# A causal convolution of four taps computed from one projection and added up by VectorE, with a new order of instructions at the end of a delta rule and in the first units of a soft mixture

## What was changed

- F's convolution: TensorE projects once (four matmuls of 256 columns). ScalarE writes u as the last tap times the projection plus the bias, and VectorE adds the other three taps from PSUM with shifts of 1, 2 and 3 tokens, three operations for each half of the channels. G's convolution stays as it was.
- Loads: conv_b, bg, forget and the taps by column come in one transfer on ScalarE's queue; the rows of taps, which only G still needs, go behind the other loads, and GpSimd multiplies them later.
- Order in the recurrence: F's gate projection stands ahead of the forget gate; three of F's four forget matmul groups stand before the turn of G; select(2), the normalisation of the third piece and the splits of an expert's weights (staging.low) are moved.
- Order at the delta rule's end: level_up(G, 4) before the statistics of F's new x, and these in two parts around level_down(G, 5); G's second values, states and second scores before the maxima of unit 0; the statistics of G's x before unit 0.
- First units: the shift of G's normalised x goes from VectorE to ScalarE; slot_logits(1, 1) stands before token_logits(1).

```diff
-        cb, bg, fb = sb("cb", 2, HC), sb("bg", 4, HC), sb("fb", 2, HC)
+        columns = sb("columns", 8 + 2 * TAPS, HC)
+        cb, bg, fb, cw = columns[:, 0:2], columns[:, 2:6], columns[:, 6:8], columns[:, 8:]
...
-        F.fg_bank, G.fg_bank = (banks[3], banks[0], banks[1], banks[2]), (banks[7], banks[6], banks[1], banks[6])
+        F.fg_bank, G.fg_bank = (banks[7], banks[1], banks[2], banks[7]), (banks[7], banks[6], banks[1], banks[6])
...
-        loads = [(cb[:, :], A["conv_b"]), (bg[:, :], A["bgl"]), (wg[:, :], A["Wgl"]), (wi[:, 0:HID], A["Wi"][:, 0:HID]), (wo[:, :], A["Wol"])]
+        loads = [(wg[:, :], A["Wgl"]), (wo[:, :], A["Wol"])]
...
                 sync.dma_start(wi[:, HID:], A["Wi"][:, HID:]).then_inc(wi_in, 16)
-                for c in range(2):
-                    at = slice(c * TAPS * HC, (c + 1) * TAPS * HC)
-                    sync.dma_start(taps[:, at], A["conv_rows"][:, at]).then_inc(taps_in[c], 16)
                 sync.dma_start(tile3(X[:, STEP:]), A["x"][STEP:, :].rearrange("(t p) d -> p t d", p=P)).then_inc(x_in[2], 16)
-                sync.dma_start(fb[:, :], A["forget"]).then_inc(fb_in, 16)
+                sync.dma_start(wi[:, 0:HID], A["Wi"][:, 0:HID]).then_inc(gate_in, 16)
                 for dst, src in loads:
                     sync.dma_start(dst, src).then_inc(loaded, 16)
+                sync.dma_start(taps[:, :], A["conv_rows"]).then_inc(taps_in, 16)
...
-                pool.wait_ge(s["xn"], 1)
+                pool.wait_ge(taps_in, 16)
+                pool.wait_ge(s["tap"], 2)
                 for c in range(2):
-                    pool.wait_ge(taps_in[c], 16)
                     of_half = taps[:, c * TAPS * HC:(c + 1) * TAPS * HC].rearrange("p (k h) -> p k h", k=TAPS)
                     p.tensor_tensor(of_half, of_half, wi[:, HID + c * HC:HID + (c + 1) * HC].unsqueeze(1).to_broadcast([P, TAPS, HC]), ALU.mult).then_inc(s["taps"], 1)
                 pool.wait_ge(F.s["y"], 2)
...
+                act.dma_start(columns[:, :], A["columns"]).then_inc(columns_in, 16)
...
+
+                def scale_bias(c):
+                    act.wait_ge(s["u_ps"], c + 1)
+                    a.activation(F.half(F.u, c), F.bank[1 + c][0:HC, :], ACT.Identity, bias=cb[:, c:c + 1],
+                                 scale=cw[:, (c + 1) * TAPS - 1:(c + 1) * TAPS]).then_inc(s["scaled"], 1)
...
                 norm.square_root(act, nc, 1)
                 copy_turned_sequence(0)
                 copy_turned_sequence(1)
+                act.wait_ge(columns_in, 16)
+                for c in range(2):
+                    scale_bias(c)
+                norm.square_root(act, nc, 2)
                 a.preload_act_table_set("natural_log_exp_and_others")
-                act.wait_ge(s["spA"], 1)
-                a.activation(sp[:, 2:4], sp[:, 0:2], ACT.Exp, scale=-1.0).then_inc(s["spB"], 1)
-                act.wait_ge(s["spC"], 1)
-                a.activation(sp[:, 6:8], sp[:, 4:6], ACT.Ln).then_inc(s["spD"], 1)
-                load_set(3, ACT.Sqrt)
-                norm.square_root(act, nc, 2)
-                act.wait_ge(loaded, 16 * len(loads))
+                act.wait_ge(s["absolute"], 1)
+                a.activation(sp[:, 2:4], sp[:, 0:2], ACT.Exp, scale=-1.0).then_inc(s["softplus"], 1)
+                act.wait_ge(s["absolute"], 2)
+                a.activation(sp[:, 6:8], sp[:, 4:6], ACT.Ln).then_inc(s["softplus"], 1)
                 load_set(4, ACT.Exp)
-                add_bias(F, 0)
                 select(0)
-                add_bias(F, 1)
+                act.wait_ge(s["sp"], 9)
+                act.wait_ge(s["hbg"], 1)
+                for c in range(3):
+                    F.decay(act, nc, c, c)
                 copy_turned(G)
-                select(2)
-                act.wait_ge(s["spF"], 7)
-                act.wait_ge(s["hbg"], 1)
-                for c in range(4):
-                    F.decay(act, nc, c, c)
+                F.decay(act, nc, 3, 3)
                 load_set(5, ACT.Sqrt)
                 act.wait_ge(s["quarter"], 1)
                 F.square_root(act, nc)
@@ -716,6 +719,7 @@
                 add_bias(G, 0)
                 staging.high(act, a.copy, 2)
                 add_bias(G, 1)
+                select(2)
                 load_set(6, ACT.Exp)
                 staging.high(act, a.copy, 3)
                 for c in range(2):
@@ -738,14 +742,13 @@
                         last = nc.tensor.transpose(part(B.bank[0], t), part(XN, B.g * TPI + t), ident)
                     last.then_inc(s["xT_ps"], 1)
...
-                def convolve_sequence(q):
+                def project_sequence(q):
                     pe.wait_ge(s["xT"], q + 1)
-                    pe.wait_ge(s["taps"], 1)
-                    for k in range(TAPS):
-                        last = mm(F.bank[1][0:HC, q * SEQ:(q + 1) * SEQ], taps[:, k * HC:(k + 1) * HC], F.xT[:, q, k:k + SEQ],
-                                  start=k == 0, stop=k == TAPS - 1)
-                    if q:
-                        last.then_inc(s["u_ps"], 1)
+                    pe.wait_ge(wi_in, 16)
+                    for c in range(2):
+                        last = mm(F.bank[1 + c][0:HC, q * SEQ:(q + 1) * SEQ], wi[:, HID + c * HC:HID + (c + 1) * HC], F.xT[:, q, TAPS - 1:], start=True, stop=True)
+                        if q:
+                            last.then_inc(s["u_ps"], 1)
...
                 for q in range(2):
                     turn_sequence(q)
-                for q in range(2):
-                    convolve_sequence(q)
-                convolve(F, 1)
-                turn(G)
+                    project_sequence(q)
+                pe.wait_ge(gate_in, 16)
+                project(F)
                 pe.wait_ge(loaded, 16 * len(loads))
                 pe.wait_ge(s["u"], 2)
-                for c in range(4):
+                for c in range(3):
                     forget_input(nc, F, c)
-                pe.wait_ge(F.s["tanh"], 2)
-                project(F)
+                turn(G)
+                pe.wait_ge(F.s["tanh"], 1)
+                forget_input(nc, F, 3)
                 convolve(G, 0)
+                pe.wait_ge(F.s["tanh"], 4)
                 project(G)
                 convolve(G, 1)
-                pe.wait_ge(F.s["tanh"], 4)
                 recurrence_out(pe, nc, F, wo, F.bank[2]).then_inc(s["out_ps"], 1)
                 pe.wait_ge(s["u"], 4)
                 pe.wait_ge(s["gelu"], 4)
...
+                def tap(c, k):
+
+                    n, behind = 2 * (TAPS - 2 - k) + c, TAPS - 1 - k
+                    if k == TAPS - 2:
+                        dve.wait_ge(s["scaled"], c + 1)
+                    else:
+                        dve.wait_ge(s["tap"], n - 1)
+                    u = F.half(F.u, c).rearrange("p (q t) -> p q t", q=2)
+                    taken = F.bank[1 + c][0:HC, :].rearrange("p (q t) -> p q t", q=2)
+                    added = v.scalar_tensor_tensor(u[:, :, behind:], taken[:, :, 0:SEQ - behind], cw[:, c * TAPS + k:c * TAPS + k + 1], u[:, :, behind:], ALU.mult, ALU.add)
+                    if k:
+                        added.then_inc(s["tap"], 1)
+                    else:
+                        added.then_inc(s["u"], 1)
+
                 for i in range(2):
                 for i in range(2):
                     norm_x(i)
...
+                dve.wait_ge(columns_in, 16)
+                v.scalar_tensor_tensor(sp[:, 0:2], fb, -1.0, fb, ALU.mult, ALU.max).then_inc(s["absolute"], 1)
+                v.tensor_scalar(hbg[:, :], bg, 0.5, None, ALU.mult).then_inc(s["hbg"], 1)
+                dve.wait_ge(x_in[2], 16)
+                norm.variance(dve, nc, X, 2)
+                tap(0, 2)
+                tap(1, 2)
+                tap(0, 1)
+                tap(1, 1)
+                dve.wait_ge(s["softplus"], 1)
+                v.tensor_scalar(sp[:, 4:6], sp[:, 2:4], 1.0, None, ALU.add).then_inc(s["absolute"], 1)
+                tap(0, 0)
+                tap(1, 0)
...
+                norm.invert(dve, nc, 2)
+                norm.apply(dve, nc, X, XN, 2).then_inc(s["xn"], 1)
                 staging.high(dve, v.tensor_copy, 0)
                 staging.low(dve, v, 0)
 
@@ -832,15 +857,14 @@
                 F.square(dve, nc, 1)
                 F.gate_input(dve, nc, 0)
                 staging.high(dve, v.tensor_copy, 1, [2])
-                staging.low(dve, v, 1, [0])
                 F.gate_input(dve, nc, 1)
-                staging.low(dve, v, 1, [1, 2])
                 for c in range(2):
                     F.weigh_input(dve, nc, c)
                     F.scan(dve, nc, c)
                 for c in range(2):
                     dve.wait_ge(s["gelu"], c + 1)
                     F.gate(dve, nc, c)
+                staging.low(dve, v, 1)
 
                 xs = X[:, 0:STEP]
                 dve.wait_ge(s["out_ps"], 1)
@@ -1705,8 +1729,8 @@
                 norm.inverse_root(pool, nc, 0, exponent)
                 split_maxima(0)
```

(68 more changed lines are left out.)

## What the kernel has to compute

```python
# layer 1, on the normalised x; HID 192, K 4
gate, u = split(x @ Wi.T)
u = conv(u, conv_w, padding=[(K - 1, 0)], groups=HID) + conv_b      # per channel, causal, 4 taps
forget, inp = split(u @ Wg.T + bg)
alpha = exp(-8 * softplus(forget_base) * sigmoid(forget))
xt = sqrt(1 - alpha ** 2 + 1e-06) * sigmoid(inp) * u
h = scan(h = alpha * h + xt)
x = x + (gelu(gate) * h) @ Wo.T
# layer 3, per token
S = a * (S - b * (S k) k^T) + b * v k^T;  o = (q S) * sigmoid(gate)
x = x + o @ Wo.T + bo
# layer 4
x = layernorm(x); logits = x @ slot_embeds^T
dispatch = softmax over tokens; combine = softmax over slots
slots = dispatch^T x;  experts on slots;  x = x + combine @ expert_out
```

## The kernel as it stood

| | us |
|---|---|
| median of 3 runs | 381.27 (380.35 to 382.9) |
| the profiled execution, its own time | 383.05 |
| span of its slowest core (core 2) | 381.3 |
| spans of its eight cores | 377.3 to 381.3 |
| TensorE busy in the span | 351.6 (92%) |
| VectorE busy | 261.9 (69%) |
| ScalarE busy | 223.8 (59%) |
| GpSimd busy | 183.5 (48%) |

### Profiler output for the unedited kernel

How to read it: one execution, slowest core, us unless ns; L and a number is a source line. 1 busy time by engine, 2 the same in 40 slices (tenths; PEclk the granted TensorE clock), 3 DMA queues, 4 the chain that set the end, 5 groups by cost and what they waited for, 6 DMA issues and landing times.

```text
span 381.3 us, 6088 instructions; the slowest of 8 cores (377.3 to 381.3 us)
## 1 busy us (share of the span) xinstructions
PE 351.6 (92%) x2067; PEld 277.7 (73%) x2067; DVE 261.9 (69%) x625; ACT 223.8 (59%) x458; POOL 183.5 (48%) x219
## 2 busy tenths in 40 slices
PE   6899899999999999999999889978789998999983
PEld 2534377676877778787878779867567775999982
DVE  5675789999777636486776776536686875745555
ACT  3888978576889667787452730123457775544310
POOL 2003455577868667696770262213047575635300
PEclk9999999999999999999999999969999998999997
DMA  6783382000000000000000795000300000000001
GB/s 154 178 223 84 74 247 77 0 1 2 1 1 2 0 0 3 1 0 2 0 0 2 212 295 158 0 3 0 113 0 3 0 2 0 3 2 0 2 2 55
DMA packets 18942, 18.07 MB, mean 47 GB/s; under 512 B 2720, under 2 KB 15360, under 8 KB 18784
## 3 DMA queue, kind: packets, MB, share of 16 engines
q1 hardware_dynamic: 18768, 17.62, 16.9%
q10 hardware_dynamic: 144, 0.07, 0.1%
HBM read 17.15 MB, written 0.52 MB: 46 GB/s over the span
## 4 chain that ended last, share of the span: by engine, by line
PE 62%; DVE 17%; issue 4%; ACT 4%; POOL 2%; POOLq 0%; DVEq 0%; ACTq 0%
PE bank L132 7%; PE bank L134 7%; PE bank L133 7%; PE bank L2028 4%; PE bank L2044 4%; PE bank L1924 3%; PE bank L1737 3%; DVE m_hs L1356 2%; PE bank L1044 2%; PE bank L1046 2%; PE bank L1045 2%; PE bank L1845 2%; PE bank L1847 2%; PE bank L1846 2%; PE bank L1748 1%
## 5 line engine op out<-in xcount | busy, mean ns | idle before, releaser
L1221 POOL TENSOR_TENSOR m_hT_low<-m_hs,m_hT_high 128x512 fp32r<-128x512 f32 x63 | 85.3, 1358 | 41.8 <-ACT m_hT_high L1148 41.7
L1356 DVE TENSOR_TENSOR m_hs<-m_hs,bank 128x512 f32<-128x512 f32 x64 | 43.5, 682 | 34.8 <-ACT m_hs L1142 23.1
L1148 ACT CAST m_hT_high<-m_hs 128x512 fp32r<-128x512 f32 x64 | 39.6, 618 | 15.9 <-DVE m_hs L1356 15.9
L1142 ACT ACTIVATE m_hs<-bank 128x512 f32<-128x512 f32 x64 | 38.3, 599 | 11.1 <-PE bank L134 10.9
L2191 ACT ACTIVATE second_work<-bank,kept_bg 128x256 f32<-128x256 f32 x32 | 13.4, 470 | 27.2 <-PE bank L134 27.2
L2462 DVE SCALAR_TENSOR_TENSOR second_work<-bank,kept_bu,second_work 128x256 f32<-128x256 f32 x32 | 14.0, 480 | 18.9 <-ACT second_work L2191 18.8
L1044 PE MATMUL bank<-m_hT_high,down_high 128*128 128x512 f32 x60 | 23.9, 399 | 0.2 <-DVE stage L1364 0.2
L1045 PE MATMUL bank<-m_hT_low,down_high 128*128 128x512 f32 x60 | 23.6, 393 | 0.0
L1046 PE MATMUL bank<-m_hT_high,down_low 128*128 128x512 f32 x60 | 23.6, 393 | 0.0
L2110 ACT ACTIVATE first_work<-bank,l_shift 128x256 f32<-128x256 f32 x32 | 14.8, 477 | 5.7 <-DVE l_shift L2300 5.7
L2028 PE MATMUL bank<-wd,second_work 128*128 128x128 f32 x128 | 17.0, 275 | 1.1 <-DVE second_work L2476 1.1
(11 more groups left out here) (560 smaller groups left out, 1099.4 us busy)
## 6 DMA issues: line engine op xcount, KB each, us to landing
stage<-in_w_gate_dram SPq DMA_DIRECT2D x8, 256.0 KB, 5.5
stage<-in_w_up_dram SPq DMA_DIRECT2D x8, 256.0 KB, 5.7
stage<-in_w_down_dram SPq DMA_DIRECT2D x8, 256.0 KB, 8.0
wg<-in_Wg_dram SPq DMA_DIRECT2D x1, 2048.0 KB, 12.6
wu<-in_Wu_dram SPq DMA_DIRECT2D x1, 2048.0 KB, 20.4
second_work<-in_bd_dram SPq DMA_DIRECT2D x1, 1024.0 KB, 4.9
const<-in_const_dram SPq DMA_DIRECT2D x1, 704.0 KB, 7.1
se<-in_slots_dram SPq DMA_DIRECT2D x1, 512.0 KB, 9.0
```

The lines of the kernel that those rows point to most:

```text
L1142: nc.scalar.activation(hs[m % DEPTH][:, :], gate_bank[m % 2][:, :], ACT.Silu).then_inc(s["silu"], 1)
L1148: nc.scalar.copy(hT[m % DEPTH][0][:, :], hu[m % DEPTH]).then_inc(s["hh"], 1)
L1221: nc.gpsimd.tensor_tensor(hT[m % DEPTH][1][:, :], hu[m % DEPTH], hT[m % DEPTH][0][:, :].bitcast(F32), ALU.subtract).then_inc(s["h"], 1)
L1356: v.tensor_tensor(hu[m % DEPTH], hs[m % DEPTH][:, :], up_bank[m % 2][:, :], ALU.mult).then_inc(s["hu"], 1)
```

## Measured

Faster: a run takes 0.94% less time than it did.

| | before | after |
|---|---|---|
| median, us | 381.5 (6 runs, 380.35 to 382.9) | 378.28 (6 runs, 377.7 to 379.08) |
| ratio, with its 95% interval | | 0.9906 (0.9885 to 0.9927) |
| spans of the eight cores, us | 377.3 to 381.3 | 374.1 to 376.0 |
| TensorE busy in the span (core 2 before, core 5 after) | 351.6 | 347.9 |
| VectorE busy, the same cores | 261.9 | 265.0 |

The account below looks back on a forecast made before the run. Two stretches, the start and the delta rule's end with the first units, were taken as bound by chains through VectorE and TensorE. 381.3 - 2.5 - 1.7 - 1 - 2 - 1.5 = 372.6, said as 373.5 us for overlaps; range 369 to 378.

Parts of the forecast that it names:

- The start: Start of the kernel: with VectorE adding the convolution's taps, u is complete some 3 us earlier; 2.5 us of gain kept.
- strongest rival: Idle TensorE's lower clock doubles 7.08 us of forget matmuls, displaced maxima hold first units: 384 us; slower by over 1% 0.04.
- The statistics out of the inversion's way: Delta rule's end: with level_up first, most of TensorE's hold from 247.01 to 249.17 goes, a gain of 1.7 us.
- A shorter wait avoids a low clock: Delta rule's end: eight matmuls took 2.03 us after eight took 1.17; a shorter wait avoids part, 1 us.
- The maxima moved back: Delta rule's end: slot maxima and token maxima leave the chain before second values and second scores, together 2 us.
- The first units: First units: normalisations go to ScalarE, second statistics to VectorE's wait; of 2.5 us of maximum reductions 1.5 us survive.

## Looking back

### Why the forecast of 373.5 us was wrong: a gain at the start that was a loss, one at the delta rule's end that ScalarE's order took back, and one in the first units that was too small

The measured change is 381.5 to 378.28 us, a ratio of 0.9906 (0.9885 to 0.9927). Its main cause is the new order in the first units of the soft mixture. From the addition of the second group's output to the copy of its turned (transposed) tokens, the median core needs 13.88 us in place of 17.62. With the second group's statistics late again and the shift of its normalised tokens back on VectorE it is 15.71, and the kernel takes 381.56 us, as long as before the change; with the token logits computed ahead of the second slot logits again as well it is 17.04 (381.36 us). Undone in this order, the two moves hold 1.8 of the 3.74 us, the swap of the logits 1.3, and 0.6 stay with what else differs there, perhaps the rows copied ahead of the addition, which was not tested. The direction, faster, was right; the size was two fifths of what was forecast, and the time fell 0.3 us above the range of 369 to 378 us. Step by step:

**1. The start: forecast 2.5 us won, measured 1.6 lost.** This is the step that failed most, by 4.1 us, and the term that failed is the low clock, which the sum put at nothing. The price of the six additions, with which VectorE now computes the first group's convolution, was right (4.1 us). Wrong was what TensorE does meanwhile. It stood idle for 3.75 us; on the core followed here its granted clock was 1.00 until 17.2 us, and from 17.3 to 21.0 us it was 0.50: 1.2 GHz, the lower of its two levels. Three of the first group's four forget-gate matmul groups (4 passes each) follow just there and pace ScalarE's decays; they took 8.73 us, 7.9 to 8.7 over the eight cores. With 14 matmuls of unused results in the gap the clock stayed at 1.00, the groups took 5.39 us on every core, and the kernel 375.79 us. So the low clock costs 2.5 us of the 378.28, and without it the dense mixture starts at 44.6 us, 0.9 earlier than before the change. The forecast named an idle TensorE with doubled forget matmuls as its strongest rival, for a time of 384 us, then gave it no part in the sum, although it subtracted as a gain elsewhere the same effect, an idle stretch and a slow stretch behind it. The Trainium skill, in "TensorE: Matmul & The Clock Gate", section "What's actually happening", puts it as "the default state is throttled, and activity releases the throttle"; the trace agrees, with 0.50 of the clock behind 3.75 us of idling and 1.00 behind the filled gap.

The other 1.6 us of this step (0.9 in place of 2.5, even with the gap filled) lie in the main ahead of the forget groups. They start 1.2 us earlier on core 2 (17.27 against 18.43), not 3. The forecast had both copies of the projection, scaled by the last tap, ready by 11.3 us; the second ended at 12.9, and the additions began at 12.28. And it left out that VectorE is held up on the way: a tensor_scalar on two columns takes 0.91 us while GpSimd multiplies the taps (13.86 to 15.80 us), and ends with them, where its neighbours of that size take 0.15 to 0.17. The additions that run beside GpSimd, each with one input in PSUM, still take 0.68. The Trainium skill's page "SBUF — State Buffer", section "SBUF: two separate sides", describes a port pair of VectorE and GpSimd that is held by an exclusive lock for a whole instruction; the 0.91 us agrees with it.

A second slow stretch, from 46 to 56 us at 0.83 to 0.85 of the clock on five of eight cores, where it was 1.00 before, stands behind 2.5 us of idling in place of 1.2. The forecast had no term for it; its price was not isolated, and filling the first gap leaves it (0.80 from 41 to 46 us and 0.93 from 46 to 56 on the core followed).

A table load of 1.28 us ahead of the first decay looked like a third loss. It is none at the low clock: with the table loaded early the kernel took 378.1 us, for the decays then wait for TensorE.

**2. The statistics out of the inversion's way: forecast 1.7 us, measured 0.6.** The forecast took the statistics of the first group's output, which stood in front of a level of the second group's inversion, as time that TensorE waits. On a core without a slow stretch, the time from the addition of the first group's output to the end of the wait for the first weighed values goes from 6.30 us (core 0, 245.73 to 252.03) to 5.67 (core 2, 248.63 to 254.30). The statistics and the small operations behind them took 1.7 us of VectorE. But TensorE still had matmuls of that level until about 247.5 us under them; its wait was 1.13 us, and 0.51 of it stay. A piece of another engine in the chain is not idle time of the one that you count.

**3. A shorter wait avoids a low clock: forecast 1 us, on two cores of eight.** Before the change cores 2 and 5 needed 22.3 us between the two outputs and the six others 20.57; the rows that the forecast read are those of core 2, which was granted 0.50 from 251 to 253 us, where core 0 had 1.00. After the change all eight need 20.12. The nine profiled kernels with the new order at the delta rule's end show no such core among 72; the two with the old order show two of eight each (22.3 and 22.6 us). For the time this is worth something, since the slowest core sets it, but as a term that every core gains it was wrong.

**4. The maxima moved back: forecast 2 us, measured nothing.** VectorE now takes the second group's second values ahead of the slot maxima, and the second scores ahead of the token maxima. From the first weighed values of the second group to its output both kernels need 14.3 to 14.5 us. But ScalarE kept its order: its sums, which need the slot maximum, stand ahead of the copy of the second values, for which TensorE waits. The maximum came later, the sums ran from 261.94 to 263.88, and the copy followed. With the copy moved ahead of the sums the stretch between the outputs falls from 20.12 to 18.82 us on all cores. So 1.3 us of the gain were there, and the unchanged order of a second engine kept them. Before the change the sums were done before the copy could start, which is why that order cost nothing then.

**5. The first units: forecast 1.5 us, measured 3.74.** The forecast took 2.5 us off the way to the following units and let 1.5 survive, holding the maxima to be only displaced. It left out the swap of slot and token logits on TensorE: before, VectorE idled for 1.41 us between two slot maxima, because the token logits were computed in between and its own order did not let it take the token maxima first. The wait of 1.71 us ahead of the first of them is now filled by the statistics. The two moves hide behind each other and behind the swap, so their price depends on the side from which it is taken: 0.8 us for the shift alone undone, 1.7 for the statistics alone (then through ScalarE, which waits with the shift), 1.8 for both, and 3.1 when both, with the earlier copy of the rows, are put alone into the kernel before. Not settled is the last 0.6 us.

**6. What the steps add up to.** +1.6, +0.2, -0.45 and -3.74 make -2.4 us for the medians of the cores. Of the 8.7 us that the forecast's terms add up to, the start misses 4.1 and the delta rule's end 4.2, and the first units give 2.2 more than forecast; that the time came close to the range is luck to that extent. The measured 3.2 us has 0.8 more than the 2.4. The likely reason, which no run isolates, is that before the change single cores lost 1.6 to 1.8 us at a low clock in a stretch, and the slowest of eight sets the time; core 6 before was granted 0.72 from 314 to 320 us and spent 36.6 us from the turned copy to the first gelu, where others spent 34.9.

### What to carry to other kernels

Before work is moved from TensorE to another engine, ask how long TensorE will stand idle and what stands right behind: here, behind 3.75 us of idling, 12 passes took 3.3 us longer on the core followed (8.73 against 5.39), and 3.2 us of useless matmuls in the gap won 2.5 us of the time. When an instruction is moved back on one engine, follow its result into every other engine's order, since whatever waits for it in front of the critical piece has to be moved too. Where two results are consumed in a fixed order by one engine, let the producer make them in that order; swapping two lines on TensorE was worth 1.3 us of the stretch, beside 1.8 for the two pieces of work that were moved.

### What the runs showed of the hardware

Here the clock fell behind an idle stretch, but not at the same moment on every core. On cores 1 and 2 it was still 1.00 when the 3.75 us of idling ended, and 0.50 or 0.51 in the next 2 us of full work; on cores 0, 3, 4, 6 and 7 it fell within the idling (0.57 to 0.87 from 14.4 to 16.1 us). On all eight the first passes behind the idling ran at 0.50 to 0.51. A stretch of waits is thus paid by the matmuls behind it.

A single core can pay for a wait that its neighbours don't: with the second group's statistics late, core 6 and core 2 run the same instructions with nearly the same busy time from 284 to 316 us, and then core 6 is granted 0.72 and core 2 the full clock. The traces do not show what sets the two apart. This adds about 1.7 us to some cores of a run, and makes the measured time of eight cores a poor witness for steps of 1 us. The two stretches behind the first group's output were a good one: in each kernel they were equal to 0.1 us on most cores, apart from single cores that met a low clock in them.
